# Memory attention's entmax search: heads stored in interleaved pairs, one bn_stats per pair, four evaluations instead of five

### Which function is being tuned?

```python
x = hidden                                   # (4, 512, 256) float32
x = x + memory_attention(layernorm(x))       # 8 heads of 128, 256 memory rows, 3 steps
x = x + ffn_block(layernorm(x))              # causal attention (16 heads), then 16 experts, top 6, and a shared one

def entmax15(x):
    x = (x - jnp.max(x, -1, keepdims=True)) / 2.0
    xs = jnp.flip(jnp.sort(x, -1), -1)
    rho = jnp.arange(1, x.shape[-1] + 1, dtype=x.dtype)
    mean = jnp.cumsum(xs, -1) / rho
    meansq = jnp.cumsum(xs * xs, -1) / rho
    ss = rho * (meansq - jnp.square(mean))
    tau = mean - jnp.sqrt(jnp.clip((1.0 - ss) / rho, 0.0, None))
    support = jnp.sum(tau <= xs, -1, keepdims=True)
    tau_star = jnp.take_along_axis(tau, support - 1, -1)
    return jnp.square(jnp.clip(x - tau_star, 0.0, None))

# memory attention
for _ in range(3):
    scores = jnp.einsum('bhsd,hnd->bhsn', xi, K) * beta
    w = entmax15(scores)
    xi = jnp.einsum('bhsn,hnd->bhsd', w, V)
```

### Which lines change?

R and r hold two heads interleaved (element n of head 2j, then of head 2j + 1), so that one bn_stats of 512 elements gives both heads' mean and spread. ScalarE does the relus of three pairs of heads without accumulators, VectorE those of the fourth; all sums are VectorE's bn_stats. There are four evaluations, two followed by a Newton step and two by a step that also uses the evaluation before; an update covers both tiles. The last relus of entmax go from VectorE to ScalarE, but for two pairs of heads of a pair's first tile. A gate and up product waits for silu and hidden separately, and TensorE's and ScalarE's order of transposes, scores and chunks is new. The stages with experts beside and the experts alone keep their numbers of matmuls.

```diff
-NEWTON = 5
-ACT_HEADS = 4
-DVE_HEADS = MH - ACT_HEADS
+DUOS = MH // 2
+ACT_DUOS = 3
+DVE_DUOS = DUOS - ACT_DUOS
+FINAL_DUOS = 2
+FINAL_ACT = 2 * DUOS - FINAL_DUOS
+EVALS = 4
+NEWTON = 2
+SLOTS = 5
+SMALL_OPS = 47
...
+    def weigh(self, pool, n):
+        m, b = self.m, self.b
+        item, c = divmod(n, NCH)
+        rows, e = CHUNKS[c], item % 2
+        if c == 0:
+            pool.wait_ge(m.cwB_in[e], b * (64 * (ITEMS // 2)) + ((item - 1) // 2 * 64 + 64))
+        pool.wait_ge(m.silu_done, b * (ITEMS * NCH) + (n + 1))
+        pool.tensor_tensor(self.act_g[0:rows, n % 2, :], self.act_g[0:rows, n % 2, :], self.cwB[0:rows, e, c, :], ALU.mult) \
+            .then_inc(m.weighted_ready, 1)
...
-        pe.wait_ge(m.hidden_ready, b * (ITEMS * NCH) + (n + (3 - self.lag)))
+        if self.lag == 2:
+            pe.wait_ge(m.hidden_ready, b * (ITEMS * NCH) + (n + 1))
         rows = CHUNKS[c]
         for which in range(2):
+            if self.lag == 1 and n > 0 and which == 0:
+                pe.wait_ge(m.silu_done, b * (ITEMS * NCH) + n)
+            if self.lag == 1 and which == 1:
+                pe.wait_ge(m.hidden_ready, b * (ITEMS * NCH) + (n + 2))
...
-        R = tile("R", [P, TB, MH, MN])
-        r = tile("r", [P, 2, DVE_HEADS, MN])
-        r_act = tile("r_act", [P, 2, ACT_HEADS, MN])
+        R = tile("R", [P, TB, DUOS, MN, 2])
+        r = tile("r", [P, 2, DUOS, MN, 2])
...
-        bn = tile("bn", [P, TB, MH, 6])
-        halves = tile("halves", [P, TB, MH, 2, 2])
-        sums = tile("sums", [P, TB, MH, 2])
-        den = tile("den", [P, TB, MH])
-        num = tile("num", [P, TB, MH])
+        bn = tile("bn", [P, 2, 2, DUOS, 6])
+        s2 = tile("s2", [P, 2, 2, MH])
+        sq, den, num, step, inv, u, w, z = (tile(n, [P, 2, MH]) for n in ("sq", "den", "num", "step", "inv", "u_m", "w_m", "z_m"))
...
+        ORDER = tuple((i, j) for i in range(2) for j in (3, 0, 1, 2))
...
-                pe.wait_ge(m.r_final, b * NS + (n + 1))
                 for u in range(MH):
                     bank, at = ps[2 + (u // 2) % 2], (u % 2) * MN
                     if u % 2 == 0:
+                        if t % 2 == 0 and u // 2 < FINAL_DUOS:
+                            pe.wait_ge(m.r_final_dve, b * (STEPS * 2 * FINAL_DUOS) + (n // 2 * FINAL_DUOS + u // 2 + 1))
+                        else:
+                            pe.wait_ge(m.r_final_act, b * (STEPS * 2 * FINAL_ACT) + (n // 2 * FINAL_ACT + (t % 2) * DUOS + u // 2 - FINAL_DUOS + 1))
...
-                        last = pe.transpose(bank[:, at + c * P:at + (c + 1) * P], R[:, t, u, c * P:(c + 1) * P], ident[:, :])
+                        last = pe.transpose(bank[:, at + c * P:at + (c + 1) * P], R[:, t, u // 2, c * P:(c + 1) * P, u % 2], ident[:, :])
...
-                        for t in other:
-                            transpose_r(t, last_s)
-                    chunk(tick(s, pair, 0))
-                    for k in range(1, NEWTON):
-                        i, half = HALVES[k]
+                        transpose_r(other[0], last_s)
+                    up(slot(s, pair, 0))
+                    down(slot(s, pair, 0) - 1)
+                    if coming < STEPS:
+                        scores(other[0], coming, 0)
+                    up(slot(s, pair, 1))
+                    if last_s >= 0:
+                        transpose_r(other[1], last_s)
+                    down(slot(s, pair, 1) - 1)
+                    for k in range(2, SLOTS):
                         if coming < STEPS:
-                            scores(other[i], coming, half)
-                        chunk(tick(s, pair, k))
-                        if coming == STEPS and k == NEWTON - 2:
-                            for t in other:
-                                project(t)
+                            scores(other[(k - 1) // 2], coming, (k - 1) % 2)
+                        elif k < 4:
+                            project(other[k - 2])
+                        up(slot(s, pair, k))
+                        down(slot(s, pair, k) - 1)
...
-            def share(k, i, pair, s):
-
-                t = pair[i]
-                act.wait_ge(m.tau_ready, b * (NS * NEWTON) + (nth(s, pair[0]) * NEWTON + 2 * (k - 1) + i + 1))
-                for j in range(ACT_HEADS):
-                    u = DVE_HEADS + j
-                    act.activation(r_act[:, i, j, :], R[:, t, u, :], ACT.Relu, bias=neg_tau[:, t, u:u + 1],
-                                   accum_out=sums[:, t, u, 0:1]).then_inc(m.act_relu, 1)
-                    relus.more()
-                for j in range(ACT_HEADS):
-                    u = DVE_HEADS + j
-                    act.wait_ge(m.act_relu, relus.value(b, relus.n - ACT_HEADS + j + 1))
-                    last = act.activation(r_act[:, i, j, :], r_act[:, i, j, :], ACT.Square, accum_out=sums[:, t, u, 1:2])
-                last.then_inc(m.act_sums, 1)
+            def sweep(pair, k, s):
+                act.wait_ge(m.tau_ready, b * (STEPS * 2 * EVALS) + (turn(s, pair) * EVALS + k))
+                act.nop(nofuse=True)
+                for i in range(2):
+                    for j in range(ACT_DUOS):
+                        for e in range(2):
+                            last = act.activation(r[:, i, j, :, e], R[:, pair[i], j, :, e], ACT.Relu,
+                                                  bias=neg_tau[:, pair[i], 2 * j + e:2 * j + e + 1])
+                        last.then_inc(m.act_relu, 1)
+                        act_n.more()
+
+            def final(t, s, first):
+                act.wait_ge(m.tau_ready, b * (STEPS * 2 * EVALS) + (nth(s, t) // 2 * EVALS + EVALS))
+                act.nop(nofuse=True)
+                for j in range(first, DUOS):
+                    for e in range(2):
+                        last = act.activation(R[:, t, j, :, e], R[:, t, j, :, e], ACT.Relu, bias=neg_tau[:, t, 2 * j + e:2 * j + e + 1])
+                    last.then_inc(m.r_final_act, 1)
...
-                    chunk(tick(s, pair, 0) - 1)
+                    chunk(slot(s, pair, 0) - 1)
                     if last_s >= 0:
-                        for t in other:
-                            save_weights(t, last_s)
-                    for k in range(1, NEWTON):
-                        chunk(tick(s, pair, k) - 1)
-                        share(k, 0, pair, s)
-                        share(k, 1, pair, s)
-                        i, half = HALVES[k]
+                        final(other[0], last_s, FINAL_DUOS)
+                        save_weights(other[0], last_s)
+                    chunk(slot(s, pair, 0))
+                    if last_s >= 0:
+                        final(other[1], last_s, 0)
+                    for k in range(1, EVALS):
+                        sweep(pair, k, s)
+                        if k == 2 and last_s >= 0:
+                            save_weights(other[1], last_s)
                         if coming < STEPS:
-                            save_scores(other[i], coming, half)
-            for t in PAIRS[1]:
-                save_weights(t, STEPS - 1)
-            relus.check()
+                            save_scores(other[(k - 1) // 2], coming, (k - 1) % 2)
+                        chunk(slot(s, pair, k))
+                    if coming < STEPS:
+                        save_scores(other[1], coming, 1)
...
-            def update(t, k, s, i):
-
-
-                w = MH if k == 0 else DVE_HEADS
-                bnv = bn[:, t, 0:w, :].rearrange("p u (e q) -> p u e q", e=2)
-                if i == 0:
-                    dve.wait_ge(m.stats_done, stats_n.value(b, sums_end[t]))
-                    dve.tensor_tensor(halves[:, t, 0:w, 1, :], bnv[:, :, :, 1], bnv[:, :, :, 1], ALU.mult).then_inc(m.small_done, 1)
-                    small_at[t] = small_n.more()
-                elif i == 1:
-                    dve.tensor_scalar(halves[:, t, 0:w, 0, :], bnv[:, :, :, 1], MN / 2.0, None, ALU.mult).then_inc(m.small_done, 1)
+            def first_sums(pair, s):
+                for i, t in enumerate(pair):
+                    for j in range(DUOS):
+                        dve.wait_ge(m.R_ready, b * (NS * 4) + (2 + 4 * nth(s, t) + j + 1))
+                        dve.bn_stats(bn[:, 0, i, j, :], R[:, t, j, :, :].rearrange("p n e -> p (n e)")).then_inc(m.stats_done, 1)
+                        stats_n.more()
+
+            def sums(pair, k, s):
+                dve.wait_ge(m.tau_ready, b * (STEPS * 2 * EVALS) + (turn(s, pair) * EVALS + k))
+                dve.nop(nofuse=True)
+                for i in range(2):
+                    for j in range(ACT_DUOS, DUOS):
+                        for e in range(2):
+                            last = dve.tensor_scalar(r[:, i, j, :, e], R[:, pair[i], j, :, e], neg_tau[:, pair[i], 2 * j + e:2 * j + e + 1], 0.0,
+                                                     ALU.add, ALU.max)
+                        last.then_inc(m.dve_relu, 1)
+                for i, j in ORDER:
+                    if j < ACT_DUOS:
```

(277 more changed lines are left out.)

13 lines of the change are left out of this document (6 added, 7 removed).

### Where does the old version spend its time?

The page is one execution under the profiler, slowest core; times in us unless marked ns, Lnnn a source line. Parts: engine busy times, 40 slices in busy tenths (PEclk is TensorE's granted clock), DMA queues, the critical chain, the costliest instruction groups (busy, mean ns, idle before and its releaser), DMA issues. The chain is left out here.

```text
span 2399.7 us, 37380 instructions
## 1 busy us (share of the span) xinstructions
PE 2088.2 (87%) x9058; PEld 1512.0 (63%) x9058; DVE 1573.1 (66%) x5928; ACT 1375.4 (57%) x4669; POOL 380.0 (16%) x422
## 2 busy tenths in 40 slices
PE   5666669998899988998889978999899988999899
PEld 4545556777566666776656656777566656777555
DVE  4899965443999975442899994441799995443211
ACT  2789854442888863441778883442588884443110
POOL 0000003330011102330011101331011110432022
PEclk9766689999999999999999998999899998999899
DMA  2000001101121102101112202010212101100232
GB/s 90 1 1 1 1 22 60 39 20 37 56 61 61 49 10 75 39 26 38 44 43 65 68 9 77 33 39 0 75 49 61 61 19 64 40 33 13 79 102 87
DMA packets 58615, 105.04 MB, mean 44 GB/s; under 512 B 6800, under 2 KB 34064, under 8 KB 58448
## 3 DMA queue, kind: packets, MB, share of 16 engines
q1 hardware_dynamic: 48080, 92.76, 12.3%
q10 hardware_dynamic: 10368, 10.49, 1.3%
HBM read 101.00 MB, written 2.23 MB: 43 GB/s over the span
## 5 line engine op out<-in xcount | busy, mean ns | idle before, releaser
L375 PE MATMUL bank<-tT,wgu 128*128 128x512 f32 (+1 forms) x864 | 402.5, 610 | 26.9 <-DVE hidden L403 25.3
L375 PEld LDWEIGHTS bank<-tT,wgu 128*128 128x128 f32 (+1 forms) x864 | 155.8, 185 | 212.7 <-issue 169.1
L777 ACT ACTIVATE r_act_True<-R_True,neg_tau_True 128x256 f32<-128x256 f32 x576 | 286.1, 513 | 6.1 <-DVE neg_tau_True L895 6.1
L363 POOL TENSOR_TENSOR act_g<-act_g,cwB 128x512 f32<-128x512 f32 (+1 forms) x96 | 122.8, 1279 | 1042.8 <-ACT act_g L395 1042.8
L929 DVE BATCH_NORM_STATS2 bn_True<-r_True 128x6 f32<-128x256 f32 x576 | 233.4, 408 | 0.0
L783 ACT ACTIVATE r_act_True<-r_act_True 128x256 f32<-128x256 f32 x576 | 232.6, 419 | 0.0
L387 PE MATMUL bank<-wd,hidden 128*128 128x256 f32 (+1 forms) x864 | 208.7, 385 | 8.6 <-DVE hidden L403 8.6
L387 PEld LDWEIGHTS bank<-wd,hidden 128*128 128x128 f32 (+1 forms) x864 | 166.0, 193 | 79.0 <-issue 51.1
L920 DVE TENSOR_SCALAR r_True<-R_True,neg_tau_True 128x256 f32<-128x256 f32 x576 | 200.4, 348 | 3.5
L1025 POOL TENSOR_SCALAR prob_rest<-prob_rest,rinv_rest 128x128 f32<-128x128 f32 x192 | 137.1, 730 | 317.9 <-DVE rinv_rest L1192 317.9
L678 PE MATMUL bank<-fold_G,wT_True 128*128 128x256 f32 x768 | 173.6, 379 | 0.0
(11 more groups left out here) (266 smaller groups left out, 4517.2 us busy)
## 6 DMA issues: line engine op xcount, KB each, us to landing
wgu<-in_wgu SPq DMA_DIRECT2D x36, 704.0 KB, 4.1
wqkv_rest<-in_wqkv SPq DMA_DIRECT2D x48, 384.0 KB, 2.9
wd<-in_wd SPq DMA_DIRECT2D x36, 256.0 KB, 2.8
cwB<-cw_dram SPq DMA_DIRECT2D x32, 256.0 KB, 3.3
wqkv_first<-in_wqkv SPq DMA_DIRECT2D x16, 384.0 KB, 3.0
cwB<-cw_dram SPq DMA_DIRECT2D x32, 192.0 KB, 4.3
wo_rest<-in_wo ACTq DMA_DIRECT2D x3, 2048.0 KB, 10.7
cwB<-cw_dram SPq DMA_DIRECT2D x32, 160.0 KB, 3.8
```

The costliest lines, as they stand in the source:

```text
L363: pool.tensor_tensor(self.act_g[0:rows, k % 2, :], self.act_g[0:rows, k % 2, :], self.cwB[0:rows, e, c, :], ALU.mult) \
L375: last = pe.matmul(self.ps[self.banks[par][which]][0:rows, :], self.wgu[:, e, which, k, c * P:c * P + rows], m.tT[:, k, :], start=(k == 0) ...
L777: act.activation(r_act[:, i, j, :], R[:, t, u, :], ACT.Relu, bias=neg_tau[:, t, u:u + 1], accum_out=sums[:, t, u, 0:1]).then_inc(m.act_rel ...
```

### How fast was the old version?

| | before |
|---|---|
| time, median of 3 | 2400.65 us |
| span of the profiled execution | 2399.7 us |
| PE busy | 2088.2 us (87%) |
| DVE busy | 1573.1 us (66%) |
| ACT busy | 1375.4 us (57%) |
| POOL busy | 380.0 us (16%) |

### Did it help?

Change in run time: +8.2%.

The changed kernel takes 2597.11 us (median of 4, 2595.56 to 2598.05) against 2399.08 us for the kernel before in the same runs: ratio 1.0821, 95% interval 1.0803 to 1.0839. It is slower by 198 us where 2343 us was forecast.

A forecast was written before the change was run, and what follows sets the result against it. VectorE was taken to bound the memory attention before the change, with TensorE taking over beside experts. Sum: 2400.65 - 30 (without experts) - 27 (beside experts) = 2343 us, range 2300 to 2385 us.

The forecast's parts named there:

- the hand-over: Last relus to transposes, weights and experts' chunk: TensorE idle 3 us a turn now, experts filling the transposes' waits.
- 48 us for a turn beside experts: Memory attention with experts: expected turn after the change, from about 49.5 us, counted as 1.5 x 18 = 27 us.
- The strongest slower case: Experts' stages: TensorE idle 6 us more a turn, 54 us less 24, time 2430 us; chance of slower 0.09.
- bare updates: Tau updates no other tile's sweep covers: without experts, their hand-overs are subtracted from the saving, leaving 5 us x 6.
- the chain behind the last relus: Last relus, transposes, weights, next experts' chunk: with bare updates, could idle TensorE 6 us more than the present 3.
- 41 us in a turn instead of 49.5: VectorE's work in a turn: bn_stats 19.3, relus 4.5, maxima 5.3, hidden products 3.1, small ones 8.5 us.
- the 57 us that were forecast as a gain: Memory attention's whole forecast saving: 30 us in the stage without experts and 27 us beside experts.
- 30 us forecast: Memory attention without experts: VectorE's saving counts nearly whole, less bare hand-overs, 5 us x 6 = 30 us.
- its 46 us of work: Turns beside experts: TensorE, busy 37.20 of 40 us, has 46 us of work a turn and takes over as bound.

### Why was the prediction wrong?

**What the change cost.** The loss comes from one order of programs that waits in a chain across three engines. ScalarE saves the second tile's weights only behind its second sweep; TensorE's transposes, and behind them the scores that VectorE needs next, wait for that. VectorE stood 11 to 13 us in 16 of the 24 turns, 195.6 us in all. With the weights saved one sweep earlier and nothing else changed, the kernel took 2409.88 us instead of 2597.11: 187 us of the loss of 198 are that one line. With ScalarE's order kept and only the maxima that VectorE waited at moved behind its own sums and update, it took 2582.86 us (one run).

**The step that failed: the hand-over.** The prediction said that TensorE's new order of transposes, scores and chunks fills the waits with experts' work, sized the hand-over by the waits of the kernel before, and came to 48 us for a turn beside experts. Such a turn took about 60.6 us, with TensorE standing 9.6 us for ScalarE's weights. The prediction read each engine's order alone. The other engines' orders decide whether a full TensorE queue can move: only two PSUM banks serve the transposes, so half of a tile's transposes wait for ScalarE, and where ScalarE has that save was in the diff. The strongest slower case named bare updates and the chain behind the last relus (2430 us, with 24 us taken off that it doesn't work out). That chain shows as a wait of 3.0 us on VectorE at the start of a turn, and the cause of the loss was another, in the middle of the turn. The Trainium skill's page "PSUM — Partial Sum Buffer", in its section "Engine vs sequencer instructions", calls the queues of ScalarE, VectorE and GpSimd strict FIFO and has TensorE's matmuls start in program order. By that rule every engine stands at its first unmet wait, and this trace agrees: VectorE had the sums of its sweep ready to do and stood 12.91 us at the maxima before them.

**VectorE's work was sized rightly.** The prediction had 41 us in a turn instead of 49.5. With the weights saved one sweep earlier, VectorE is busy 41.02 us of a turn of 49.20. The interleaved bn_stats took 677 ns (0.67 us predicted) and eight of them in a row 4.84 us, so that each starts about 595 ns after the one before (4840 less 677, by 7). The Trainium skill's page "Perfetto Trace Analysis", in its section "Optimizing Scalar/DVE Operations", gives about 60 ns of overhead for VectorE on SBUF, and says that the profiled latency holds about as much again, which overlaps with the next instruction. Here the part that overlaps is 677 less 595, 82 ns, more than the page's 60.

**That it would become time was wrong.** This is the second error, worth the 57 us that were forecast as a gain. The 8 us of a turn that VectorE was spared turned into waits in places where it now has nothing else in its program. In the kernel with the weights saved one sweep earlier it waits 3.0 us at a turn's start, before a hidden product, for the routing weight on GpSimd (which itself waits for silu on ScalarE), and 3.8 us for scores, and turns beside experts take 49.0 to 49.5 us where they took 48.9 to 49.4; only the first one of each such stage became shorter, 44.0 us instead of 47.1 to 48.2. Before, an update of one tile lay between the sweeps of the other, and VectorE was busy 39.72 of 40 us. The stage without experts had 30 us forecast and gave none: its turns from the second on take 44.9 to 47.3 us with the weights saved earlier, against 44.4 before.

**That TensorE would set the turn was wrong too.** The prediction took its 46 us of work as the floor under all of the turn. Two runs test it, both starting from the kernel with the weights saved one sweep earlier, 2409.88 us. With half of the experts' down columns left out beside the memory attention, 51 us less of TensorE's busy time, it took 2406.08 us, only 4 less. With the two long updates of a turn replaced by Newton steps, 2.8 us a turn or 67.6 us in all less of VectorE's chain, it took 2342.09 us, 68 less. An update for both tiles leaves ScalarE without a sweep (6.0 us idle before the third one) and delays the hidden product that TensorE needs. In the prediction's sum, bare updates had a price in the stage without experts only. That 2342.09 us is next to the 2343 us of the forecast is chance: it needed ScalarE's save moved and the long steps left out. Whether weaving the long updates between other work, instead of shortening them, brings the same was not tried, nor what the 3.0 us at the start of a turn cost.

**Part of the wait is TensorE's clock.** TensorE stands from 768.21 to 777.80 us before one of these waits ends. Its windows around that (start and end, length, then busy us of PE, weight loads, DVE, ACT and POOL, then granted clock, DMA share and GB/s):

```profile
768.20:771.00 2.80, 0.01 (x1) 0.00 (x0) 2.66 (x7) 1.32 (x4) 1.26 (x1) 1.00 0.78 257
773.00:775.00 2.00, 0.00 (x0) 0.00 (x0) 0.00 (x0) 2.00 (x6) 0.00 (x0) 0.50 0.00 0
779.50:781.50 2.00, 2.00 (x7) 1.63 (x6) 0.00 (x0) 0.63 (x2) 0.00 (x0) 0.50 0.02 4
783.00:785.00 2.00, 2.00 (x10) 1.77 (x9) 0.01 (x1) 0.00 (x0) 0.00 (x0) 0.96 0.00 0
```

The granted clock is 1.00 (2.4 GHz) at first, 0.50 (1.2 GHz) while TensorE stands on, still 0.50 when it works again, and 0.96 from 783 us; over the whole wait, 772.07 to 784.99 us, it is 0.60. From 725.30 to 753.10 us, behind another such wait, it is 1.00. The eight transposes that end the standing take 1.95 us and the eight down products behind them 3.62, against 1.21 and 1.89 at the full clock in the same stage: 2.5 us of the 12.9. The stall thus makes itself longer.

### What carries over to other kernels?

When a change reorders the programs of several engines, follow one value through all of them: for each wait, write down which instruction releases it and what stands ahead of that one in its engine's program. A sum of work by engine, even a right one, gives only the floor. And cutting the work of a full engine brings time only where no other engine's wait stands close behind: 2.1 us less of TensorE's work in the part where it was full shortened that part by 0.3. See which engine is without gaps in each part of a turn, and keep short chains such as the updates covered by other work; left bare, 67.6 us of them were 68 us of time.

### What did the runs show of the hardware?

Operands at a stride of two float32 cost next to nothing here: VectorE's relu took 350 ns against 348, and ScalarE's 515 ns against 513 (that one with an accumulator, without the read of it). Eight of TensorE's transposes in a row took 1.11 us against 1.10, and the eight behind a wait for ScalarE 1.21 against 1.15. A bn_stats of 512 elements started 595 ns after the one before it in a row of them. TensorE's first work after 9.6 us of standing was slower than at the full clock: 1.95 us for 1.21 (transposes), then 3.62 for 1.89 (down products).
